# Reordered head and second batch of a graph-attention layer: evictions, label sums, shifts and the load of W1

### Which function is being tuned?

```python
vcq = concatenate([v, where(v.sum(-1) == 0, 0, q[:, None, :])], -1)
self_feat = vcq @ W_self.T + b_self
output = self_feat
for d in range(2):
    A = (adj if d == 0 else swapaxes(adj, 1, 2))[:, :, :20, :]
    cond, label_bias = A.sum(-1), A @ w_bias + b_bias
    kv = self_feat[:, :20]
    qh = (self_feat @ Wq[d].T + bq[d]).reshape(B, N, 16, 32)
    kh = (kv @ Wk[d].T + bk[d]).reshape(B, 20, 16, 32)
    aff = einsum('bnhd,bmhd->bnhm', qh, kh) / sqrt(32)
    aff = where(cond[:, :, None, :] > 0, aff, -9e15) + label_bias[:, :, None, :]
    out_t = einsum('bnhm,bmf->bnhf', softmax(aff), kv)
    output += einsum('bnhf,hgf->bnhg', out_t, Wout[d]) + bout[d]
return v + relu(output)
```

### Which lines change?

Three places. In the head, W1 comes in four loads with a semaphore each, and ScalarE converts its first chunk ahead of the query row. Further on in the head, ScalarE copies the bias sums (`c4`) and the first features ahead of the second chunk's values and evicts the key products ahead of other work; VectorE puts the query additions and low halves ahead of label sums and of value lows. In the second batch (b = 1), VectorE shifts the first scores before the label sums, and takes the first two sums behind the third shift and the row sums behind the fourth; other batches keep their order.

```diff
-            sp.dma_start(w1raw, a["w1T"]).then_inc(s_w1, 16)
+            for c in range(FC):
+                sp.dma_start(w1raw[:, c], a["w1T"][:, c]).then_inc(s_w1[c], 16)
...
-            act.wait_ge(s_q, 1)
-            nc.scalar.activation(qrow[:], gen[0:B, 0, :], ACT.Copy).then_inc(s_qrow, 1)
-            act.wait_ge(s_w1, 16)
             for c in range(FC):
+                act.wait_ge(s_w1[c], 16)
                 nc.scalar.activation(w1h[:, c], w1raw[:, c], ACT.Copy).then_inc(s_w1h, 1)
+                if c == 0:
+                    act.wait_ge(s_q, 1)
+                    nc.scalar.activation(qrow[:], gen[0:B, 0, :], ACT.Copy).then_inc(s_qrow, 1)
...
             labels(0, range(1, L, LG))
-            value_high(1, 0)
             act.wait_ge(s_cp, 1)
             nc.scalar.activation(c4[:].rearrange("h b m -> h (b m)"), aff[0:D * QG, 0, 0, 0:KV], ACT.Copy).then_inc(s_c4, 1)
             act.wait_ge(s_bo, 2)
             sf_high(0, 0, 0)
             sf_high(0, 0, 1)
             labels(0, range(2, L, LG))
-            value_high(1, 1)
+            value_high(1, 0)
             evict_g(0, 0)
             evict_g(0, 1)
+            value_high(1, 1)
             edge_terms(0)
-            sf_high(0, 0, 2)
             evict_g(0, 2)
             evict_g(0, 3)
+            sf_high(0, 0, 2)
             value_high(2, 0)
...
             add_query(0, 0, 0)
             add_query(0, 0, 1)
-            value_low(1, 0)
             label_mask(0)
             dve.wait_ge(s_nzc, 1)
             row_sums(1, 0, xn[:], s_xnin, 16)
-            value_low(1, 1)
+            value_low(1, 0)
             g_low(0, 0)
             g_low(0, 1)
-            label_sum(0, 0)
-            label_sum(0, 1)
+            value_low(1, 1)
             add_query(0, 0, 2)
             g_low(0, 2)
             g_low(0, 3)
+            label_sum(0, 0)
+            label_sum(0, 1)
             row_sums(1, 1, xn[:], s_xnin, 32)
...
+                if b == 1:
+                    shift(b, slot, 0)
+                    dve.wait_ge(s_bx, b * T + T)
+                    label_sum(n, 0)
+                    label_sum(n, 1)
+                    shift(b, slot, 1)
+                    label_mask(b + 2)
+                    shift(b, slot, 2)
+                    total(b, slot, 0)
+                    total(b, slot, 1)
+                    shift(b, slot, 3)
+                    row_sums(b + 2, 0, xn[:], s_xnin, b * 32 + 48)
+                else:
                     (the order of before; there b == 1 had label_sum x2, shift 0,
                      row_sums, label_mask, shift 1, total 0, shift 2, total 1, shift 3)
```

More of the change, by code:

```diff
@@ L148, in build @@
         nz_dram = nc.dram_tensor("nz_scratch", (B, N), F32, kind="Internal").ap()
-        s_small, s_late, s_q_in, s_w1, s_w2, s_kvx = sem("small_in"), sem("small_late_in"), sem("q_in"), sem("w1_in"), sem("w2_in"), sem("kvx_in")
+        s_small, s_late, s_q_in, s_w2, s_kvx = sem("small_in"), sem("small_late_in"), sem("q_in"), sem("w2_in"), sem("kvx_in")
+        s_w1 = [sem("w1_in0"), sem("w1_in1"), sem("w1_in2"), sem("w1_in3")]
         s_wk = [sem("wk_in0"), sem("wk_in1"), sem("wk_in2"), sem("wk_in3")]
@@ L1133, in batch @@
                 next_g = ahead >= 1 and slot == 1
-                if ahead >= 1:
+                if b == 1:
+                    shift(b, slot, 0)
                     dve.wait_ge(s_bx, b * T + T)
@@ L1137, in batch @@
                     label_sum(n, 1)
-                if ahead == 2 and b > 1:
-                    row_sums(b + 2, 0, xn[:], s_xnin, b * 32 + 48)
[L1140 to L1150, removed]
+                    shift(b, slot, 1)
[4 more added lines that the diff above has]
+                    shift(b, slot, 3)
+                    row_sums(b + 2, 0, xn[:], s_xnin, b * 32 + 48)
+                else:
+                    if ahead >= 1:
+                        dve.wait_ge(s_bx, b * T + T)
+                        label_sum(n, 0)
+                        label_sum(n, 1)
+                    if ahead == 2:
+                        row_sums(b + 2, 0, xn[:], s_xnin, b * 32 + 48)
+                    shift(b, slot, 0)
+                    if ahead == 2:
+                        label_mask(b + 2)
+                    shift(b, slot, 1)
+                    total(b, slot, 0)
+                    shift(b, slot, 2)
+                    total(b, slot, 1)
+                    shift(b, slot, 3)
                 if ahead == 0:
```

### What did one profiled run look like?

The page is one execution under the profiler, slowest core; times in us unless marked ns, Lnnn a source line. Parts: engine busy times, 40 slices in busy tenths (PEclk is TensorE's granted clock), DMA queues, the critical chain, the costliest instruction groups (busy, mean ns, idle before and its releaser), DMA issues.

```text
span 638.0 us, 10099 instructions
## 1 busy us (share of the span) xinstructions
PE 627.8 (98%) x3791; PEld 558.8 (88%) x3791; DVE 525.8 (82%) x736; ACT 387.7 (61%) x713; POOL 433.2 (68%) x400
## 2 busy tenths in 40 slices
PE   9999999999999999999999999999999999999996
PEld 6977898889898898989898898989898898989893
DVE  5896899879797888879797888879796888877666
ACT  5556748757485665757485655757485656753342
POOL 0302388875977587975977587966977587966952
PEclk9999999999999999999999999999999999999999
DMA  9975435945757284835856294835856384835161
GB/s 335 412 260 159 146 92 203 214 163 102 277 92 243 60 250 127 211 133 99 285 107 226 65 251 129 227 116 116 268 122 202 73 257 119 224 120 123 46 142 67
DMA packets 54319, 109.51 MB, mean 172 GB/s; under 512 B 27838, under 2 KB 37822, under 8 KB 47422
## 3 DMA queue, kind: packets, MB, share of 16 engines
q1 hardware_dynamic: 52110, 93.13, 44.4%
q0 software_dynamic: 2160, 15.73, 13.8%
HBM read 88.05 MB, written 20.78 MB: 171 GB/s over the span
## 4 chain that ended last, share of the span: by engine, by line
PE 85%; DVE 8%; POOL 3%; DMA 2%; issue 1%; ACT 1%; SPq 0%; DVEq 0%; POOLq 0%; ACTq 0%
PE aff L531 33%; PE aff L511 10%; PE gen L475 8%; PE gen L476 8%; PE gen L477 8%; PE tp L543 4%; PE aff L475 3%; PE aff L477 2%; PE aff L476 2%; PE aff L588 2%; POOL z L1216 1%; PE gen L543 1%; DVE wol L1015 1%; DMA v_scratch<-z 1%; DVE rsum L880 1%
## 5 line engine op out<-in xcount | busy, mean ns | idle before, releaser
L531 PE MATMUL aff<-gh,sfh 128*128 128x320 f32 x512 | 116.8, 309 | 0.6 <-DVE z L944 0.6
L531 PE MATMUL aff<-gh,sfl 128*128 128x320 f32 x512 | 116.7, 309 | 0.0
L531 PE MATMUL aff<-gl,sfh 128*128 128x320 f32 x512 | 116.7, 309 | 0.0
L1216 POOL TENSOR_TENSOR z<-cb,bx 128x640 f32<-128x640 f32 x64 | 98.8, 1585 | 11.0 <-PE tp L477 10.5
L1209 POOL TENSOR_TENSOR xl<-x,xh 128x512 fp32r<-128x512 f32 x62 | 83.2, 1386 | 33.5 <-DVE wkl L1006 24.0
L475 PE MATMUL gen<-xh,w1h 128*128 128x512 f32 x256 | 105.0, 410 | 0.0
L476 PE MATMUL gen<-xl,w1h 128*128 128x512 f32 x256 | 101.2, 395 | 0.0
L477 PE MATMUL gen<-xh,w1l 128*128 128x512 f32 x256 | 101.2, 395 | 0.0
L1213 POOL TENSOR_TENSOR sfl<-sff,sfh 128x512 fp32r<-128x512 f32 x48 | 61.1, 1286 | 57.3 <-ACT sfh L683 57.3
L832 ACT ACTIVATE z<-z 128x640 f32<-128x640 f32 x64 | 47.3, 739 | 81.9 <-POOL z L1228 79.6
L1228 POOL TENSOR_TENSOR z<-z,mx 128x640 f32<-128x640 f32 x63 | 81.5, 1294 | 14.1 <-DVE mx L946 14.0
(11 more groups left out here) (147 smaller groups left out, 1191.7 us busy)
## 6 DMA issues: line engine op xcount, KB each, us to landing
x<-in_x SPq DMA_DIRECT2D x16, 1024.0 KB, 8.8
xn<-in_xn SPq DMA_DIRECT2D x31, 512.0 KB, 5.4
sff<-in_x POOLq DMA_DIRECT2D x15, 1024.0 KB, 8.7
out_y<-sff SPq DMA_DIRECT2D x15, 1024.0 KB, 4.9
msk<-in_mask SPq DMA_DIRECT2D x17, 880.0 KB, 8.0
cb<-c_scratch SPq DMA_DIRECT2D x16, 320.0 KB, 7.0
nz<-nz_scratch SPq DMA_DIRECT2D x16, 256.0 KB, 3.3
wkT<-in_wkT SPq DMA_DIRECT2D x4, 512.0 KB, 8.7
```

The source lines that it names most:

```text
L531: mm = nc.tensor.matmul(aff[:, t % 2, half, 0:SH], s, g[:, f, slot, half * SH:(half + 1) * SH], start=(f == 0 and i == 0), stop=(f == FC - ...
L1216: nc.gpsimd.tensor_tensor(z[slot][:, t, :].rearrange("p (q e) -> p q e", q=QG), cb[:].rearrange("p (q e) -> p q e", q=QG), bx[:, t].rearra ...
```

### How fast was the old version?

| | |
|---|---|
| median of 3 runs | 640.5 us (639.99 to 643.62) |
| profiled execution | 639.92 us, span 638.0 us |
| TensorE matmuls (PE) | 627.8 us busy, 98% of the span |
| TensorE weight loads (PEld) | 558.8 us, 88% |
| VectorE (DVE) | 525.8 us, 82% |
| GpSimd (POOL) | 433.2 us, 68% |
| ScalarE (ACT) | 387.7 us, 61% |
| granted TensorE clock | full in all 40 slices |

### What happened to the run time?

The kernel needs nearly the same time, 0.27% less.

| | before | after |
|---|---|---|
| median of 20 runs | 640.88 us (639.91 to 643.62) | 639.3 us (637.66 to 641.91) |
| ratio | | 0.9973, interval 0.9964 to 0.9982 |
| profiled execution | 639.92 us, span 638.0 us | 640.19 us, span 638.4 us |

The change takes about 1.7 us (0.27%). The profiled execution of after is as long as that of before because TensorE's granted clock fell to half in its tail (9 of the 20 executions of after, and 13 of the 43 of before with a clock on record, have a mean clock of 0.998 or less), so the two traces are compared up to 628 us.

A forecast was written before the change was run, and what follows sets the result against it. TensorE, busy 98% of the span, was taken as the bound; a head gain of 1.5 us, with most of the second batch's 0.6 us and perhaps 0.2 us given back, left about 1.4 us: 640.5 - 1.4 = 639.1 us, between 637.3 and 640.8.

The forecast's parts named there:

- The bias sums: Head, before the first key products: TensorE's 0.6 us wait for ScalarE's small copy, stuck behind a value eviction, goes.
- The low halves of the key products: Head: of 0.9 us of waits behind these low halves, about 0.4 us, where VectorE does two label sums first, goes.
- W1 in four loads: Head: four loads let ScalarE start a chunk before the query row, gaining 0.2 us.
- The sum for the head: All head gains together, with each gap a little larger than recorded: put at 1.5 us.
- the stretched records: Head gaps: records stretch a matmul's end by nearly 0.2 us, so each gap is really a little larger.
- The second batch: The 0.6 us wait for shifted scores goes; GpSimd's chain gives most back, and perhaps 0.2 us of the head's gain.
- It reaches the end: Later batches keep their order and TensorE waits in none, so the remaining gain, about 1.4 us, reaches the end.
- The other side: Postponed row sums make next loads late and moved value evictions delay stores: about 642 us; no separate chance given.

### Why was the prediction right?

The forecast was 639.1 us, 1.4 us off the time before; the median is 639.3 us, 1.6 us below its own before (640.88 us), and the ratio of 0.9973 stands for 1.7 us. The cause is the order in ScalarE's and VectorE's lists in the head: it takes idle time out of TensorE, which bounds the kernel from there to the tail. With these moves alone the kernel took 638.98 us against 640.41 us on the same chip, and in each of the five profiles of kernels that have them TensorE gains 1.72 or 1.73 us between the first value products and the third key products, whatever it lost or gained earlier. That the two times meet to 0.2 us is partly luck: without a fall of TensorE's clock (a mean granted clock of 0.999 or more) the changed kernel took 638.14 us (11 executions), with one 640.04 us (9), and 639.3 us is the median of the two kinds together. The forecast has no term for the clock.

- **The bias sums.** The forecast read 0.6 us from the waits and said that the real gap is larger, since a matmul's recorded end is stretched. TensorE's lead grows by 0.82 to 0.86 us there, in each of these profiles. The Trainium skill (Trainium Kernel Development and Optimization, Performance Expectations) calls matmul busy time a bad metric for how close a kernel is to roofline, because matmuls are pipelined. The traces agree: with the clock at full, the same 3,791 matmuls count 627.8 us busy in before and 626.6 us in the changed kernel, so most of the 1.5 us gained was idle time that had been counted as busy.
- **The low halves of the key products.** About 0.4 us was forecast for the head; it was 0.9 us, 0.2 at the second and 0.7 at the third key products. The 0.2 us was not in the waits at all: TensorE's modelled ends hid it. The term was mis-sized.
- **W1 in four loads.** 0.2 us was forecast and does not last. TensorE starts these products 0.33 us ahead when the query's product ends on time (11.31 for 11.64 us), but the value products start at 33.73 us against 33.71 us. They wait for an eviction by VectorE that stands in its list behind low halves of the output weights. VectorE was 0.32 us ahead at 25.27 us and lost it in one of those subtractions, which took 2.28 us where it had taken 1.93 us, both times beside a busy GpSimd. With four loads and nothing else the kernel took 640.9 us, ratio 1.0002 (0.999 to 1.0013). The step that failed is that a wait in front of one product was taken as time saved, though a second wait 22 us later ended no earlier. What the loads are worth together with the head's moves is not settled: without a fall of the clock the moves alone took 638.56 us (seven executions) and the moves with the loads 637.65 us (four), on two chips on which the kernel before took 640.28 and 640.32 us.
- **The sum for the head.** 1.5 us was forecast: 0.6, 0.4 and 0.2 us, and 0.3 us for the stretched records. 1.7 us was measured: 0.8, 0.9 us and nothing. That the errors nearly cancel is luck.
- **The second batch.** The forecast was that 0.6 us goes and most of it, and 0.2 us of the head's gain, comes back at the next key products. In the trace TensorE's lead grows by 0.84 to 0.87 us and shrinks by 1.10 to 1.12 us, a loss of 0.2 to 0.3 us. The mechanism is the one named: the first sum behind the third shift leaves GpSimd idle for 0.68 us before its first normalisation, and its chain, otherwise nearly full, ends the exponential that VectorE's list must take before those key products' low halves. With the sum put ahead of the shift GpSimd started 0.73 us earlier, TensorE waited 1.3 instead of 1.6 us, and no lead was lost from the third key products on (1.40 us there, 1.41 us behind the second batch). With the second batch's part alone the kernel took 640.59 us, ratio 0.9993 (0.9981 to 1.0005).
- **It reaches the end.** The lead at the second batch's key products, 1.43 us in an execution with the full clock throughout, stays the same within 0.1 us up to the last matmul, and the span was 1.5 us shorter. The forecast said that TensorE waits in none of the later batches. It does wait near the end, 1.1 and 1.0 us, but as long in either kernel, so that takes nothing of the lead.
- **The other side.** Late loads after the postponed row sums did not appear in TensorE's waits. A late load did limit the chain, but it was that of the values: 0.40 us of GpSimd's time once the sum was early. It needs no moved value eviction: with the second batch's part alone it was 0.33 us. With the head's moves alone that load ended the chain, and 0.3 us of the lead went.

What stays open is the size of the gain. A further timing of the whole change gave a ratio of 0.9961 (0.9948 to 0.9974), that is 2.5 us, where the traces account for 1.5 us. Part of this is the clock: five of the 17 executions of the kernel before had a fall there and none of the five of the changed kernel. Without a fall the times are 638.35 and 640.28 us, 1.9 us apart, and the traced execution of the kernel before was a quick one (span 638.0 us; 638.4 us is the median without a fall). The head's part with the four loads is 2.7 us below the kernel before without a fall (637.65 and 640.32 us), of which about 0.7 us stays without a cause. The arrival of the first x differs by as much from execution to execution (ScalarE begins on it between 23.3 and 25.2 us in eight profiles); whether that makes the difference was not tried.

### What carries over to other kernels?

Where one engine is full, compare the start of the same instruction in two traces: the lead grows where a change helps and shrinks where it is given back, and both show even where the recorded waits hide them. A small eviction that an engine needs should not stand behind a large one that waits for a store; but a shorter wait is worth only what the next wait, fed by another chain, leaves of it.

### What did the hardware show that was not expected?

TensorE's granted clock fell to half of full speed, from the 2.4 to the 1.2 GHz level, in the middle of a kernel. In the traced execution with only the second batch changed (one of two in eleven with a mean clock below 0.999), TensorE waited 2.0 us for a low half, and its clock was at half behind that wait. The stretches (us, length, then busy us and count of PE, PEld, DVE, ACT, POOL, then the clock and the DMA's share):

```profile
128.00:130.00 2.00, 0.29 (x2) 0.00 (x0) 1.69 (x3) 1.95 (x4) 1.43 (x2) 1.00 1.07 422
130.00:132.00 2.00, 1.74 (x7) 1.74 (x8) 1.60 (x3) 0.37 (x1) 1.94 (x2) 0.59 0.95 388
132.00:134.00 2.00, 2.00 (x10) 2.00 (x10) 0.54 (x1) 0.97 (x2) 1.61 (x2) 0.55 0.89 335
134.00:136.00 2.00, 2.00 (x11) 1.70 (x10) 1.13 (x3) 0.70 (x1) 0.00 (x0) 1.00 0.04 10
```

The key products behind that wait lost 1.7 us (from 0.63 us behind the kernel before at its end to 2.30 us). The wait of 1.6 us at the same place left the clock at full in both profiles of the whole change. In the tail of after, behind the two waits of 1.1 and 1.0 us, the fall cost 1.6 us (TensorE's distance to the execution with the full clock grows from 0.3 to 1.9 us). Before and that execution have the same two waits and no fall:

```profile
624.00:626.00 2.00, 0.93 (x3) 0.13 (x2) 1.93 (x4) 0.00 (x0) 1.65 (x3) 1.00 0.00 0
626.00:628.00 2.00, 1.04 (x8) 0.76 (x8) 1.35 (x4) 1.32 (x3) 0.39 (x1) 1.00 0.00 0
628.00:630.00 2.00, 1.95 (x8) 1.57 (x8) 1.79 (x3) 0.74 (x2) 0.00 (x0) 0.58 0.00 0
630.00:632.00 2.00, 2.00 (x13) 1.21 (x15) 0.69 (x1) 0.60 (x1) 0.00 (x0) 0.56 0.03 8
```

The Trainium skill (TensorE: Matmul & The Clock Gate, Part 1) says of the start of a kernel that the number of matmuls at the lower level varies from run to run. These traces agree: in two executions of the changed kernel 13 and 11 matmuls start before the clock's record turns to full (at 7.11 and 6.01 us). The falls later on vary too: of 20 executions of after, 9 had a mean clock of 0.997 and a median of 640.04 us, 11 had 0.999 or more and a median of 638.14 us. The difference, 1.9 us, is larger than the whole effect of this change.

VectorE was slower beside GpSimd. Its subtractions of the low halves of the output weights (128x1024, four in each of the eight traces) took 1.21 us in all 14 cases in which GpSimd was idle, and 1.85 to 2.33 us in the 18 in which GpSimd worked during part or all of them. So a load that is late for GpSimd can delay TensorE through VectorE, though VectorE does not wait for it: with the late x the third of these subtractions took 1.85 instead of 1.21 us.
